# A two-batch decoder layer on eight cores: the order of the weight transfers' use and of every engine's calls is rewritten

**Profiler page.** The page is one execution under the profiler, slowest core; times in us unless marked ns, Lnnn a source line. Parts: engine busy times, 40 slices in busy tenths (PEclk is TensorE's granted clock), DMA queues, the critical chain, the costliest instruction groups (busy, mean ns, idle before and its releaser), DMA issues.

```text
span 132.4 us, 3152 instructions; the slowest of 8 cores (128.8 to 132.4 us)
## 1 busy us (share of the span) xinstructions
PE 116.1 (88%) x966; PEld 84.3 (64%) x966; DVE 93.2 (70%) x335; ACT 85.6 (65%) x277; POOL 68.7 (52%) x149
## 2 busy tenths in 40 slices
PE   5849899599999999999999999999998999889700
PEld 2214386449384467879789769988696985568500
DVE  2514860865966986999598999374687658698883
ACT  3134551644999999999498986998466532762530
POOL 4023982397994989888949996792600011000000
PEclk9999986869999999999999999999999999999985
DMA  2984987600000000000000000000000000000002
GB/s 74 207 126 174 232 259 56 160 10 0 2 0 0 0 0 5 0 0 0 5 5 2 5 0 0 5 0 0 0 0 7 20 5 0 2 0 5 0 0 59
DMA packets 5936, 4.72 MB, mean 36 GB/s; under 512 B 1952, under 2 KB 5280, under 8 KB 5920
## 3 DMA queue, kind: packets, MB, share of 16 engines
q1 hardware_dynamic: 5632, 4.46, 14.9%
q10 hardware_dynamic: 288, 0.07, 0.2%
HBM read 4.26 MB, written 0.26 MB: 34 GB/s over the span
## 4 chain that ended last, share of the span: by engine, by line
PE 57%; DVE 16%; SPq 12%; issue 6%; DMA 4%; ACT 4%; DVEq 0%; ACTq 0%
PE ps L540 8%; PE ps L567 8%; PE ps L493 6%; PE ps L581 6%; PE ps L511 5%; PE ps L551 5%; PE ps L520 4%; DMA bo<-xbo 4%; PE ps L608 3%; DVE xmax L1078 2%; DVE xrden L1091 2%; SPq L382 2%; SPq L389 2%; PE ps L663 2%; DVE ln_st L855 2%
## 5 line engine op out<-in xcount | busy, mean ns | idle before, releaser
L1376 ACT ACTIVATE pr<-pr,nmin 128x130 f32<-128x130 f32 (+1 forms) x48 | 20.4, 434 | 0.0
L493 PE MATMUL ps<-wqk,xnT 128*128 128x512 f32 x32 | 16.3, 645 | 2.4 <-DMA wqk<-w_kv 2.3
L1659 POOL TENSOR_TENSOR pr<-pr,rden 128x512 f32<-128x512 f32 x16 | 16.2, 1042 | 0.9 <-DVE rden L1042 0.9
L1595 POOL TENSOR_TENSOR front<-front,rn 128x512 f32<-128x512 f32 x16 | 16.4, 1045 | 0.2
L1035 DVE CUSTOM_DVE_ANT_0 pr<-ps,dist,nullmin 128x128 f32<-128x128 f32 (+1 forms) x48 | 15.7, 392 | 0.6 <-PE ps L540 0.6
L997 DVE TENSOR_REDUCE ssq<-sq 128x8 f32<-128x512 f32 x16 | 10.3, 677 | 4.9 <-ACT sq L1341 3.7
L567 PE MATMUL ps<-pT,val 128*64 128x128 f32 x192 | 13.0, 278 | 0.2
L1283 ACT ACTIVATE ln_small<-ln_mv,eps 128x1 f32<-128x1 f32 (+1 forms) x14 | 4.1, 292 | 12.7 <-DVE ln_mv L857 6.7
L567 PEld LDWEIGHTS ps<-pT,val 128*64 128x64 f32 x192 | 10.4, 136 | 2.9 <-issue 2.1
L663 PE MATMUL ps<-warm 128*128 128x256 bf16 x79 | 12.1, 283 | 0.1
L540 PE MATMUL ps<-kT,qT 64*128 64x128 f32 (+1 forms) x128 | 11.8, 332 | 0.2 <-ACT kT L1367 0.2
(11 more groups left out here) (158 smaller groups left out, 264.0 us busy)
## 6 DMA issues: line engine op xcount, KB each, us to landing
wqk<-w_q SPq DMA_DIRECT2D x1, 512.0 KB, 5.0
wqk<-w_kv SPq DMA_DIRECT2D x1, 512.0 KB, 8.4
pr<-wqT SPq DMA_DIRECT2D x1, 512.0 KB, 7.5
wv<-w_kv SPq DMA_DIRECT2D x1, 512.0 KB, 10.4
wo<-wout SPq DMA_DIRECT2D x1, 512.0 KB, 8.2
xp<-w1b SPq DMA_DIRECT2D x1, 258.0 KB, 3.2
xin<-x SPq DMA_DIRECT2D x2, 128.0 KB, 5.5
xp<-w2T SPq DMA_DIRECT2D x1, 256.0 KB, 3.4
```

The costliest lines, as they stand in the source:

```text
L493: pe.matmul(bank("qk", i)[:], xnT[n][:, P * t:P * (t + 1)], wqk[:, HD * k + 512 * g:HD * k + 512 * (g + 1)], start=True, stop=True).then_i ...
L1376: act.activation(pr[u][:, h, :], pr[u][:, h, :], ACT.Exp, bias=nmin[:, u, h:h + 1], scale=-1.0, accum_out=den[:, u, h:h + 1]).then_inc(exp ...
L1595: pool.tensor_tensor(v, v, rn[:, NT * n + t, g, HG * k:HG * (k + 1)].unsqueeze(2).broadcast_to([P, HG, DH]), ALU.mult).then_inc(qk_normed, 1)
L1659: pool.tensor_tensor(v, v, rden[:, u, hs].unsqueeze(2).broadcast_to([P, heads, P * (t + 1)]), ALU.mult).then_inc(probs_normed, 1)
```

**Starting point.**

| | before |
|---|---|
| time, median of two | 134.0 us (133.56 to 134.45) |
| the profiled execution's own time | 134.27 us |
| its span, slowest core | 132.4 us (all cores 128.8 to 132.4) |
| TensorE busy | 116.1 us, 88% |
| VectorE busy | 93.2 us, 70% |
| ScalarE busy | 85.6 us, 65% |
| GpSimd busy | 68.7 us, 52% |
| TensorE's share of the chain of waits | 57% |
| loads and stores | 4.72 MB |

**Reference program.**

```python
# x (16, 256, 128), ctx (16, 64, 128), fp32
xn  = (x - mean(x)) * rsqrt(var(x) + 1e-5) * gamma
q   = l2norm(heads(xn @ w_q)) * q_scale                 # 16 heads of 64
k   = l2norm([null_k, heads(xn @ w_k)]) * k_scale       # 2 null keys per head
v   = [null_v, heads(xn @ w_v)]
a   = softmax(8 * q @ k.T - slope_h * distance, causal) @ v
x   = layernorm(x + a @ w_out)
a   = softmax(qx @ kx.T / sqrt(8)) @ vx                 # cross attention, 16 heads of 8, over ctx
x   = layernorm(x + a @ wo.T + bo)
x   = layernorm(x + (x @ W1.T + b1) @ W2.T + b2)        # weights of its own for each core's tokens
```

**Modification.**

- ScalarE's queue issues `gamma` ahead of the identity matrix.
- The query weights come in two transfers of 512 columns, each with a semaphore of its own.
- In the first batch all four query projections stand ahead of the four key projections; the index `qk_item` follows.
- The lists of all engines are reordered, the banks of PSUM and the division of the copies and squares among engines are assigned anew, and the number of `keep_warm` matmuls falls from 79 to 54.
- On TensorE `context_kv`, `merged_nulls` and `merge_ffn` now stand, in this order, ahead of the second batch's `x_turn(1)`. On VectorE `spread_value_bias`, which reads `bo`, now stands behind the second batch's normalization.

```diff
 def qk_item(n, t, g, k):
-    return 2 * (2 * (NT * n + t) + g) + k
+    return 4 * k + (2 * t + g if k else 2 * g + t) if n == 0 else 2 * (2 * (NT * n + t) + g) + k
...
-QK_DVE = (4, 15)
-QKT_DVE = (1, 3, 5, 8, 9, 10, 13)
-V_DVE = (0, 5)
-PT_DVE = (1, 10, 11, 13, 14, 20, 23)
+QK_DVE = (2, 7, 10, 14, 15)
+QKT_DVE = (0, 4, 11)
+V_DVE = (0, 1, 7)
+PT_DVE = (0, 1, 2, 5, 13, 17, 18, 19, 20, 22)
...
 # SyncE
             sp.dma_start(xin[:, 0:NT, :], x_dram[:, 0:NT]).then_inc(xin_loaded[0], 16)
-            sp.dma_start(wqk[:, 0:HD], w_q).then_inc(wq_loaded, 16)
+            for g in range(2):
+                sp.dma_start(wqk[:, 512 * g:512 * (g + 1)], w_q[:, 512 * g:512 * (g + 1)]).then_inc(wq_loaded[g], 16)
...
 # TensorE: project_qk
-                if n == 0 and t == 0:
-                    pe.wait_ge(wk_loaded if k else wq_loaded, 16)
+                if n == 0:
+                    pe.wait_ge(wk_loaded if k else wq_loaded[g], 16)
...
 # TensorE: the list up to the last projection of the second batch
             x_turn(0)
-            keep_warm(5, 1)
+            keep_warm(4, 1)
             project_qk(0, 0, 0, 0)
-            keep_warm(2, 2)
+            project_qk(0, 1, 0, 0)
+            project_qk(0, 0, 1, 0)
+            project_qk(0, 1, 1, 0)
             project_qk(0, 0, 0, 1)
-            project_qk(0, 0, 1, 0)
             project_qk(0, 0, 1, 1)
-            project_qk(0, 1, 0, 0)
             project_qk(0, 1, 0, 1)
-            project_qk(0, 1, 1, 0)
+            project_qk(0, 1, 1, 1)
+            keep_warm(8, 1)
             turn_null_keys()
-            project_qk(0, 1, 1, 1)
+            turn_qk(0, 0, 0, 0)
+            context_kv()
             merged_nulls()
-            turn_qk(0, 0, 0, 0)
-            keep_warm(3, 4)
-            turn_qk(0, 0, 0, 1)
-            keep_warm(8, 6)
+            merge_ffn()
+            keep_warm(5, 7)
             x_turn(1)
+            turn_qk(0, 1, 0, 0)
             project_nulls(0)
-            context_kv()
             project_qk(1, 0, 0, 0)
             project_qk(1, 0, 0, 1)
+            keep_warm(4, 6)
+            turn_ffn()
+            project_nulls(1)
             turn_qk(0, 0, 1, 0)
+            bias_of_values()
+            turn_qk(0, 1, 1, 0)
+            turn_qk(0, 0, 0, 1)
+            project_qk(1, 0, 1, 0)
             scores(0, 0)
-            project_nulls(1)
-            merge_ffn()
-            bias_of_values()
-            project_qk(1, 0, 1, 0)
             project_qk(1, 0, 1, 1)
             project_qk(1, 1, 0, 0)
             project_qk(1, 1, 0, 1)
-            keep_warm(7, 2)
-            turn_ffn()
-            turn_qk(0, 0, 1, 1)
-            turn_qk(0, 1, 0, 0)
-            turn_qk(0, 1, 0, 1)
-            scores(0, 1)
             project_qk(1, 1, 1, 0)
             project_qk(1, 1, 1, 1)
+            turn_qk(0, 0, 1, 1)
+            turn_qk(0, 1, 0, 1)
+            keep_warm(2, 0)
+            scores(0, 1)
...
 # VectorE: from the first batch's last sums
+            sum_squares(0, 1, 1, 1)
             copy_wn()
+            ln1_begin(1)
+            scale_xnT(1)
+            ln1_end(1)
+            scale_rows()
             spread_value_bias()
-            ln1_begin(1)
-            ln1_end(1)
-            scale_xnT(1)
-            sum_squares(0, 1, 0, 1)
-            sum_squares(0, 1, 1, 0)
-            sum_squares(0, 1, 1, 1)
-            scale_rows()
+            centre_ffn()
+            shape_values(0)
+            shape_values(1)
+            add_value_bias()
             copy_qkT(0, 0, 0, 1)
...
 # ScalarE
+            act.dma_start(gam[:], gamma).then_inc(gam_loaded, 16)
             act.dma_start(ident[:], ident_in).then_inc(ident_loaded, 16)
-            act.dma_start(gam[:], gamma).then_inc(gam_loaded, 16)
...
 # ScalarE, in front of the second batch's copies
+            copy_w12raw()
             ln_seed('ln1', 2, 4)
```

More of the change, by code:

```diff
@@ L49 @@
 BANK = {
-    'nkT': (0,),
-    'wn': (2,),
+    'nkT': (1,),
+    'wn': (5,),
     'nullv': (6,),
[L53 to L62, removed]
[8 rows of a table removed]
[L71 to L76, removed]
-}
-QK_DVE = (4, 15)
-QKT_DVE = (1, 3, 5, 8, 9, 10, 13)
-V_DVE = (0, 5)
-PT_DVE = (1, 10, 11, 13, 14, 20, 23)
-AOT_DVE = (0, 1)
-XPT_DVE = (0, 1, 2)
-SQ_POOL = (1, 2, 3, 5, 9, 12, 13)
+    'kx': (3,),
+    'vx': (4,),
+    'bo2': (0,),
+    'w12raw': (6,),
+    'w12': (6,),
+    'xnT': (0, 7),
+    'qk': (1, 2, 3, 4, 5, 6, 7, 0, 2, 5, 7, 0, 6, 5, 1, 2),
+    'null': (1, 7),
+    'v': (6, 0, 5, 4, 7, 0, 3, 4),
+    'qkT': (2, 0, 1, 2, 5, 3, 4, 4, 1, 6, 0, 2, 1, 5, 4, 3),
[8 rows of a table added]
+    'xpT': (0, 1, 2, 1, 7, 5, 4, 7),
+    'xpv': (0, 0, 6, 5),
+    'xsum': (1, 3, 2, 1),
+    'y2': (3, 4, 0, 3),
+    'r2T': (4, 7, 2, 6),
+    'h2': (1, 1, 5, 4),
+}
+QK_DVE = (2, 7, 10, 14, 15)
+QKT_DVE = (0, 4, 11)
+V_DVE = (0, 1, 7)
+PT_DVE = (0, 1, 2, 5, 13, 17, 18, 19, 20, 22)
+AOT_DVE = (0, 6)
+XPT_DVE = (0, 1)
+SQ_POOL = (0, 1, 2, 10, 11, 15)
 WARM_UP = 8
@@ L247, in program @@
         lv, sd, nw, rs, hv = ({n: ln_small[:, len(LN) * q + k, :] for k, n in enumerate(LN)} for q in range(5))
-        wq_loaded = sem("wq_loaded")
+        wq_loaded = [sem(f"wq{g}_loaded") for g in range(2)]
         wk_loaded = sem("wk_loaded")
@@ L723, in _ @@
             scores(1, 3)
-            weigh_values(0, 0)
-            weigh_values(0, 1)
+            project_v(1, 1, 1)
+            turn_probs(0, 1)
             turn_probs(0, 2)
             turn_probs(0, 3)
-            keep_warm(2, 6)
+            weigh_values(0, 1)
             weigh_values(0, 2)
+            weigh_values(0, 3)
             join_heads(0, 0)
-            weigh_values(0, 3)
             turn_qk(1, 0, 0, 0)
@@ L741, in _ @@
             join_heads(0, 1)
-            turn_qk(1, 1, 1, 0)
+            turn_probs(1, 0)
+            turn_probs(1, 1)
             turn_qk(1, 1, 1, 1)
-            keep_warm(6, 6)
+            turn_nulls(1)
+            turn_probs(1, 2)
             scores(2, 2)
@@ L777, in _ @@
             weigh_values(1, 7)
+            weigh_cross_values(0)
+            join_heads(1, 1)
             weigh_values(2, 0)
-            join_heads(1, 1)
             weigh_values(2, 1)
@@ L782, in _ @@
             weigh_values(2, 3)
-            weigh_cross_values(0)
+            keep_warm(5, 2)
             x1_turn(1)
             join_heads(2, 0)
+            merge_cross_heads(0)
+            turn_nulls(2)
             turn_probs(2, 4)
+            turn_probs(2, 5)
             cross_q(1)
-            turn_probs(2, 5)
+            r2_turn(0)
+            turn_probs(2, 6)
             cross_scores(1)
-            weigh_values(2, 4)
-            weigh_values(2, 5)
+            feed_forward(0)
             turn_nulls(3)
-            merge_cross_heads(0)
-            turn_probs(2, 6)
             turn_probs(2, 7)
@@ L815, in _ @@
             cross_q(2)
-            keep_warm(4, 2)
+            keep_warm(3, 5)
             cross_scores(2)
-            keep_warm(3, 0)
+            keep_warm(2, 7)
             x1_turn(3)
@@ L1129, in _ @@
             ln1_begin(0)
+            clear_nkT()
             set_eps()
@@ L1158, in _ @@
             null_minima(1, 1)
[L1159 to L1163, removed]
+            copy_qk(1, 0, 1, 0)
             denominators(0, 0)
-            mask_scores(0, 2)
-            sum_squares(1, 0, 0, 1)
             sum_squares(1, 0, 1, 0)
             sum_squares(1, 0, 1, 1)
+            mask_scores(0, 2)
             sum_squares(1, 1, 0, 0)
+            mask_scores(0, 3)
             sum_squares(1, 1, 0, 1)
-            sum_squares(1, 1, 1, 0)
[L1172 to L1176, removed]
+            copy_v(0, 0, 0)
+            copy_v(0, 0, 1)
+            copy_pT(0, 0)
+            denominators(0, 1)
+            copy_qk(1, 1, 1, 0)
+            copy_qk(1, 1, 1, 1)
+            sum_squares(1, 1, 1, 0)
             sum_squares(1, 1, 1, 1)
-            copy_pT(0, 1)
             mask_scores(1, 0)
@@ L1183, in _ @@
             mask_scores(1, 4)
+            copy_pT(0, 1)
+            copy_pT(0, 2)
             copy_aoT(0, 0)
@@ L1187, in _ @@
             mask_scores(1, 7)
[L1188 to L1192, removed]
+            copy_v(1, 1, 1)
+            copy_qkT(1, 0, 1, 1)
+            denominators(1, 0)
+            null_minima(2, 0)
             copy_null_v()
-            null_minima(2, 0)
             null_minima(2, 1)
+            denominators(1, 1)
             mask_scores(2, 0)
@@ L1213, in _ @@
             mask_scores(3, 1)
+            cross_shift(0, 0)
+            cross_shift(0, 1)
             mask_scores(3, 2)
             mask_scores(3, 3)
[L1216 to L1219, removed]
+            copy_xpT(0, 0)
+            copy_xpT(0, 1)
+            copy_pT(2, 1)
             denominators(2, 1)
-            copy_xpT(0, 0)
             denominators(3, 0)
-            copy_pT(2, 1)
-            copy_pT(2, 2)
-            copy_xpT(0, 1)
+            norm_cross_out(0)
             add_y(1)
@@ L1228, in _ @@
```

(152 more changed lines are left out.)

102 lines of the change are left out of this document (43 added, 59 removed), and 16 rows, old and new, of the table BANK.

**After the run.** Change in run time: +4.8%.

The change makes the kernel slower: 140.92 us (median of 11 runs, 139.76 to 144.44). Against the kernel before, run on the same chips, the ratio is 1.048 (95% interval 1.043 to 1.053), that is 6.4 us on 134.0 us. The profiled execution took 143.46 us; its spans are 134.9 to 136.5 us on four undisturbed cores (2 to 5) and 141.1 to 141.4 us on the others.

A forecast was written before the change was run, and what follows sets the result against it. The prediction took TensorE to bound the kernel from about 25 us on. Its terms, 2.8 + 0.5 - 1.1 - 1.0 - 1.0 = +0.2 us, gave 134.2 us, between 131.0 and 137.2 us.

The forecast's parts named there:

- largest term: Ahead of the second batch's first projection on TensorE: it starts about 2.8 us later.
- credits: Later on TensorE, time won back: 1.1 us for `merge_ffn`, 1.0 us for fillers, 1.0 us for spared waits.
- The second batch's first projection near 29.5 us, 2.8 us later, with 0.5 us for the clock.: TensorE's front: `context_kv` and `merge_ffn` wait for transfers ahead of the transpose, 2.8 us; longer idling before 26 us, perhaps 0.5 us.
- VectorE's new list takes the wait away from the normalization.: On VectorE, second batch: the normalization no longer stands behind the 3.48 us wait for `bo`.
- 1.1 us back for `merge_ffn`: On TensorE: `merge_ffn`, done ahead of the second batch's transpose, is out of the way later, minus 1.1 us.
- 1.0 us for nine fillers: In TensorE's dense stretch: some nine filler matmuls are gone, minus 1.0 us.
- 1.0 us for GpSimd's lead: GpSimd and the first batch's sums run ahead by several microseconds, sparing perhaps 1.0 us of TensorE's later waits.
- Gamma first and the halves change next to nothing.: In the transfers: gamma's earlier issue and the split query weights matter little, as no wait for either stands in the rows.
- The opposite rival: Scores start 4 us later and ScalarE, full after 40 us, pays it all: 137.5 us; slower by over 2% had 0.22.

**Why the prediction was wrong.**

The forecast was 134.2 us, no change, between 131.0 and 137.2 us. Measured were 140.92 us, 4.8% above the kernel before. The direction of its largest term was right, its size was not, and its credits did not come.

**The main cause.** The whole slowdown lies ahead of `scores(0, 1)`, and all of it goes through to the end. From the start of that call to the end of the span every undisturbed core needs 93.5 to 93.8 us with the lists of before and 91.8 to 91.9 us with the new ones, whatever the front does: with fronts that put its start anywhere from 41.9 to 52.7 us, that number stayed within 0.15 us. The difference of 1.8 us is the two projections (0.86 us each at the full clock) that the new order has done by then. So what stands behind that call, with its new order, its new division of the copies and 23 fillers fewer, neither costs nor gains anything on balance. The start itself moved from 36.6 to 44.4 us in the median of the cores, 7.8 us; less 1.8 us that makes 6.0 us, of 6.4 us measured.

**What makes the front late.** The query projections ahead of the key projections let TensorE finish the first batch's eight projections 4.3 us earlier (15.2 us instead of 19.5 us, on an undisturbed core of each kernel). But then its list offers only calls that are not ready: the null keys, which VectorE has at 19.5 us, then `context_kv`, which needs `bo` at 21 to 23 us, and behind it `merged_nulls` and `merge_ffn`, all ahead of the second batch's transpose. From the start of the call behind these eight to `scores(0, 1)` it is 28.0 us on the one core instead of 16.8 us on the other. Of that TensorE is idle for 4.0 us instead of 0.2 us, and its clock stands at 1.2 GHz for most of 20 to 30 us instead of at 2.4, a shortfall of 5.1 us against none. The rest is work: 18.9 against 16.6 us, two projections in the main. Idle 3.8 us more, clock 5.1 us, work 2.4 us, less the lead of 4.3 us: 7.0 us, by which `scores(0, 1)` starts later on these two cores. Over all cores the clock's part is smaller, as most of the kernel before lose some of it too: the shortfall from 15 to 36 us is 5.1 us in the median against 1.7 us.

Putting only `context_kv`, `merged_nulls` and `merge_ffn` ahead of the second batch in the kernel before cost 3.6% (3.0 to 4.3%). In the changed kernel, moving `context_kv` and `merge_ffn` back behind the second batch's first projections won nothing (141.1 us), because the wait for the null keys was left, and with it the same loss by the clock (5.2 us). So this first idle stretch alone brings the low clock. The wait for `bo` without the one for the null keys was not tried in the changed kernel.

The steps of the prediction, in its order. The first is the one that failed by most:

- *The second batch's first projection near 29.5 us, 2.8 us later, with 0.5 us for the clock.* It started at 31.9 us in the median of the cores, 6.5 us later than before (25.4). What was mis-sized is the clock, priced at 0.5 us. The prediction took the landing of the last feed-forward transfer, 26.3 to 26.8 us, for the gate, and on core 1 of the profiled run it does land at 26.9 us. `merged_nulls`, which stands between `context_kv` and `merge_ffn` and is not in the sum, would have been over before that at the full clock, where it takes 1.84 us. At half the clock it took 3.58 us, and TensorE reached `merge_ffn` at 28.04 us, 1.1 us behind the landing. From there to the projection it took 4.05 us, where 2.5 us had been booked. With fillers that held the clock, the stretch from the start of `context_kv` to that projection took 5.5 us instead of 9.3 us: 3.8 us. In that kernel, and in the one before with only these three calls moved, TensorE did wait for the transfer on some cores (0.5 to 1.7 us), so the gate was real and stands right behind the low clock. The idle stretch from 16 us, ahead of the null keys, was not looked for at all; it follows from the first lines of the new list, where eight projections stand in one row and the null keys' norm stands behind seven sums on VectorE.
- *VectorE's new list takes the wait away from the normalization.* It does not: `copy_wn`, ahead of `ln1_begin(1)`, waits 6.30 us for `merged_nulls`, against 3.48 us for `bo` before.
- *1.1 us back for `merge_ffn`, 1.0 us for nine fillers, 1.0 us for GpSimd's lead.* From the first projection to `scores(0, 1)` the new kernel needs 12.4 us on an undisturbed core against 11.3 us, and from there on it gains 1.8 us, of which 1.7 us are two projections moved. Together 0.7 us, where 3.1 us had been booked. Behind `scores(0, 1)` there are 23 fillers fewer (31 instead of 54; on an undisturbed core 4.55 instead of 7.89 us busy), but TensorE is idle for 12.4 us there instead of 10.0 us: what they gave back was waited away. What each of the three terms was worth by itself was not measured.
- *Gamma first and the halves change next to nothing.* Right: alone they measured 1.000 (0.996 to 1.004).
- *The opposite rival, all of a 4 us lag of the scores is paid by a full ScalarE, 137.5 us.* That the lag is paid in full was right, with the lag too small: `scores(0, 1)` starts 7.8 us later. That ScalarE is what makes it so is not shown; TensorE is busy for 96% of the time behind that call until about 18 us before the end.

On the clock the rows agree with what the Trainium skill says on its page "TensorE: Matmul & The Clock Gate", section "What's actually happening": "the default state is throttled, and activity releases the throttle". Here TensorE was busy for 1.53 of 5 us, and was then granted 0.50 for the next 5 us in which it was busy for 4.67 us; the full clock came back when it had been busy for all of 25 to 30 us.

Left open: no front was tried in the changed kernel that starts `scores(0, 1)` as early as before. If the 91.8 us hold there too, a start at 36.6 us would give a span of 128.4 us; the earliest start measured with the new lists is 41.9 us.

**What to carry to other kernels.**

Where one engine is nearly dense to the end, compare two orders by the start of one late call and the time from there to the end: if the second number stays, the front is the whole answer. When calls are moved for the landing of transfers, walk the bounding engine's list entry by entry with the time at which each is ready, since work finished earlier buys nothing if the next entry is not ready, and idle time is paid twice, as a wait and as half the clock on what follows. Removing one of two idle stretches can show nothing, and fillers were no cure here: 46 of them took about 5 us to save 3.8 us of low clock.

**What the hardware showed that was not expected.**

The time from the start of `scores(0, 1)` to the end repeats within 0.15 us over all undisturbed cores of six kernels with the new lists, although the starts differ by up to 10.8 us, and within 0.3 us over 24 cores of three kernels with the old ones.

With 46 fillers more, five of six runs of the changed kernel had two to four cores granted 0.80 to 0.82 of the clock on the average, and took 148.9 to 150.5 us; the kernel before, between them on the same chip, took 132.6 to 134.6 us in all of its 13 runs. With `context_kv` and `merge_ffn` moved back and 41 fillers added, all four runs were hit. That the fillers are the cause is not shown: two of four runs of a rearrangement without more fillers were hit on that first chip too, and the kernel before was hit in six of seven runs on another. In the changed kernel's profiled run core 1 shows the level itself, from 80 us on:

```profile
80.00:90.00 10.00, 9.91 (x74) 8.21 (x74) 7.69 (x37) 8.39 (x27) 2.34 (x3) 0.81 0.01 2
90.00:100.00 10.00, 10.00 (x128) 8.83 (x127) 4.59 (x13) 7.67 (x31) 6.65 (x8) 0.81 0.01 2
```

The Trainium skill describes a peak-current limiter on its page "TensorE: Matmul & The Clock Gate", section "Seeing it yourself": 13/16 of the clock, which is 0.8125, for a whole die once three of its cores run dense matmuls. The level agrees, the extent does not: in most of the runs hit, two neighbouring cores of a die had it (for example 0.818 and 0.819 on cores 6 and 7, with 0.957 and 0.987 on cores 4 and 5 of the same die), and the measurement decides.
